# A graph layer on one core: the projection's constant row moved from matmuls of pass 3 into the rows that pass 2 stores, with rings of four for the scattered sums

## The chip, the cores and the metric

One core of one Trainium2 chip runs the whole program. The metric is the device time in microseconds (us) of one execution; where runs are compared, the median of them. TensorE is PE (its weight loads PEld), VectorE DVE, ScalarE ACT, GpSimd POOL, and SyncE SP, which here only issues DMAs.

## What is computed

50,000 nodes with 256 features, 25,000 edges. A layernorm of x feeds a two-layer graph convolution and a linear attention with a gate; both are added to x, and the sum goes through a layernorm and a feed-forward product in logarithms. Cut to what matters here:

```
xn  = layernorm(x)
h1  = 0.9*(A(xn W1) + b1) + 0.1*xn                 # A: edges, with self-loops
gnn = 0.9*(A(h1 W2) + b2) + 0.1*h1
k   = softmax over the nodes of (xn Wk);  ctx = k^T v per head
gate= sigmoid(gelu(xn Wg1 + bg1) Wg2 + bg2)
mix = (xn Wq ctx * gate) Wproj + bproj
x2  = x + gnn + mix
out = x2 + ffn(layernorm(x2))
```

All terms of x2 that depend on neither node nor edge are one row of 256 numbers, `c_row` = 0.9 b2 + 0.09 b1 + bproj.

## The kernel before, in words

Nodes are taken in 98 tiles of 512 (128 partitions, 4 rows each); every pass handles one tile per step, and 256 edges (two columns of 128) go with each tile. After a setup there are four passes, each a block of its own with a barrier behind it. Every engine has its own program, written out by hand, and engines wait for each other by semaphores; `walk` runs a step for each tile, and `a.ahead(k)` is the tile k steps on. Buffers are rings of two (index `a.b`) or four (`a.u`). `after(engine, s, t - 3)` waits until tiles up to t - 4 have done s, so it is the wait of a ring of four; with `t - 1` it is that of a ring of two.

- Pass 1 (`g_`) normalizes, stores the transposed tile and two products.
- Pass 2 (`k_`) makes the keys and the softmax sums and does the first layer's edges. Its PE step: `keys` (12 matmuls into pK), `exp_sums` of the tile before, `edge_sums`, `exp_rows`. ACT's step: `exps` (of pK), `base` of the next tile, `take_sums` (L1132: pC to the buffer `comb`), `take_exps`, `first_parts`, `first_of_messages`. POOL's step: `scatters` of the tile before (two indirect DMAs that add `comb` into h1_d), `gathers` three tiles ahead, then three small copies (`of_roots` two, `of_edges` one). A scatter may only start when the scatter before it has landed (L909), since both may add to one row.
- `base` in pass 2 writes the second layer's initial rows: xb = x * scale + shift, rows 0 and 1 of a tile on ACT (L1090), rows 2 and 3 on DVE (L948). SP stores xb into agg2_d (L862) and behind it, in the same queue, issues the loads of a tile three ahead: xTf (L845), drow (L848), xt (L852).
- Pass 3 (`m_`) does attention output, gate, projection and the second layer's edges. In `projection`, PE puts `c_row` into each half of pZ by one matmul of `ones` with `c_parts` (512 columns, L1412) and adds the products onto it. POOL scatters `comb` into agg2_d (L1254), again one behind the other.
- Pass 4 (`f_`) adds agg2_d and zb_d, and does the feed-forward part.

`take_sums` of tile t waits for the scatter that last read the same buffer of `comb`:

```
after(act, scattered, 32 * (a.t - 1))
a_.activation(comb[a.b][:, :, 0:D], pC[:, :, :], ACT.Copy).then_inc(comb_r, 1)
```

## Time and profile before

| what | value |
|---|---|
| median of 3 runs (lowest, highest) | 3238.07 us (3236.35, 3238.24) |
| the profiled execution: its time, its span | 3238.8 us, 3237.1 us |
| setup and pass 1, until about | 840 us |
| pass 2, 840 to 1668 us | 828 us |
| pass 3, 1668 to 2592 us | 924 us |
| pass 4, 2592 to 3237 us | 645 us |
| busy over the span: PE, DVE, ACT, POOL | 94%, 84%, 71%, 69% |
| mean granted TensorE clock | 0.981 |

The span goes from the first to the last instruction of the profiled execution. The passes follow one another, so each has its own bound, and the busy shares above are means over all of them. The groups of the profile named `k_` are of pass 2, `m_` of pass 3. In the timeline a DMA's row is the time in which it is issued, not that of its transfer.

### The profile page before, as it was taken

The numbers are of one execution on the slowest core, as the hardware profiler recorded it, in microseconds if no ns is written. First come the engines' busy times: TensorE is split into PE (matmuls) and PEld (weight loads), VectorE is DVE, ScalarE is ACT, GpSimd is POOL, SyncE is SP. The second block draws the span as 40 slices with busy tenths as digits, with TensorE's granted clock in tenths as the row PEclk, the third lists the DMA queues.
The fourth block names the chain that finished last, engine by engine and source line by source line (L and its number), as shares of the span: only waits on it lengthen the run. The fifth ranks groups of instructions, "written<-read, shape, count | busy, mean of one in ns | idle before, by whom it ended". The sixth has DMA issues, their size and how long they took to land. (4 is left out here: it accounts for less than half of the span.)

```text
span 3237.1 us, 66914 instructions
## 1 busy us (share of the span) xinstructions
PE 3049.8 (94%) x16330; PEld 2565.2 (79%) x16330; DVE 2721.3 (84%) x6957; ACT 2305.1 (71%) x4221; POOL 2243.4 (69%) x2580
## 2 busy tenths in 40 slices
PE   7869999999799999999979999999999979999998
PEld 4558888888688888888868888888888867777777
DVE  8979999999587777777758888888888779999997
ACT  0047777777577777777748888888888767777776
POOL 0037677777677787787757777777777667777776
PEclk9979999999899999999989999999999989999999
DMA  1049999999799999999979999999999767777775
GB/s 55 4 170 334 325 332 325 329 332 330 259 275 265 269 273 274 272 267 270 268 198 260 276 279 276 278 279 275 281 278 279 192 246 247 247 252 246 247 247 180
DMA packets 351014, 832.63 MB, mean 257 GB/s; under 512 B 46588, under 2 KB 174653, under 8 KB 350967
## 3 DMA queue, kind: packets, MB, share of 16 engines
q1 hardware_dynamic: 269431, 727.56, 65.2%
q0 software_dynamic: 81536, 104.53, 18.1%
q8 instruction: 19, 0.31, 0.0%
q14 instruction: 28, 0.23, 0.0%
HBM read 468.45 MB, written 363.47 MB: 257 GB/s over the span
## 5 line engine op out<-in xcount | busy, mean ns | idle before, releaser
L1589 POOL TENSOR_TENSOR f_x2b<-f_x,ffnb_row 128x256 f32<-128x256 f32 x392 | 357.4, 941 | 134.5 <-issue 72.1
L1254 POOL DMA_INDIRECT agg_d<-m_comb,m_rowi x196 | 319.4, 1630 | 145.6 <-DMA agg_d<-m_comb,m_rowi 58.2
L609 POOL TENSOR_TENSOR g_roots<-g_ve,minus_half 128x8 f32<-128x8 f32 x98 | 187.3, 1912 | 327.0 <-DVE g_ve L686 327.0
L915 POOL DMA_INDIRECT h_d<-k_comb,k_rowi x196 | 314.8, 1606 | 124.5 <-ACT k_comb L1132 38.7
L1046 PE MATMUL k_pG<-k_xt,k_en 128*128 128x257 f32 x1568 | 362.9, 383 | 22.1 <-ACT k_en L1126 21.1
L1687 PE MATMUL f_pA<-wabsT,f_absx 128*128 128x256 f32 x1568 | 370.1, 379 | 0.0
L1046 PEld LDWEIGHTS k_pG<-k_xt,k_en 128*128 128x128 f32 x1568 | 291.8, 189 | 88.8 <-ACT k_en L1126 33.8
L1687 PEld LDWEIGHTS f_pA<-wabsT,f_absx 128*128 128x128 f32 x1568 | 297.3, 190 | 41.7
L207 PE MATMUL g_pPQ<-wpq_hi,g_xTh 128*128 128x512 f32 x784 | 315.6, 403 | 0.0
L207 PE MATMUL g_pPQ<-wpq_hi,g_xTl 128*128 128x512 f32 x784 | 309.2, 394 | 0.0
L207 PE MATMUL g_pPQ<-wpq_lo,g_xTh 128*128 128x512 f32 x784 | 307.1, 392 | 0.0
L892 POOL DMA_INDIRECT k_xg<-q_d,k_info x196 | 262.3, 1338 | 59.5 <-issue 47.3
L795 ACT ACTIVATE g_qs<-g_pPQ,g_dv 128x256 f32<-128x256 f32 x392 | 184.6, 471 | 123.7 <-PE g_pPQ L207 123.3
L776 ACT ACTIVATE g_xn<-g_xt,g_roots 128x255 f32<-128x255 f32 x392 | 231.7, 592 | 53.5 <-DVE g_r L700 53.1
L1237 POOL DMA_INDIRECT m_xg<-h_d,m_info x196 | 214.4, 1094 | 60.1 <-issue 60.1
L643 POOL DMA_INDIRECT g_dvd<-dinv_d,g_info x196 | 196.0, 1000 | 48.0 <-issue 44.2
L977 DVE TENSOR_REDUCE k_blkmax<-k_pK 128x2 f32<-128x1024 f32 x98 | 120.0, 1224 | 125.4 <-PE k_pK L207 125.4
L207 PE MATMUL m_pZ<-wproj_hi,m_yTh 128*128 128x256 f32 x784 | 219.6, 280 | 0.0
L207 PE MATMUL m_pZ<-wproj_hi,m_yTl 128*128 128x256 f32 x784 | 219.2, 280 | 0.0
L207 PE MATMUL m_pZ<-wproj_lo,m_yTh 128*128 128x256 f32 x784 | 219.1, 279 | 0.0
L1704 ACT ACTIVATE f_xf<-f_x,f_nmr,f_rstd 128x256 f32<-128x256 f32 x392 | 203.2, 600 | 20.5 <-DVE f_nmr L1634 20.5
L1332 DVE SCALAR_TENSOR_TENSOR m_yT<-m_gT,m_pO 128x1024 f32<-128x1024 f32 x98 | 119.6, 1220 | 108.3 <-issue 107.8
(275 smaller groups left out, 9661.9 us busy)
## 6 DMA issues: line engine op xcount, KB each, us to landing
h_d<-g_h SPq DMA_DIRECT2D x98, 528.0 KB, 4.5
m_h<-h_d SPq DMA_DIRECT2D x98, 528.0 KB, 6.1
g_xt<-in_x SPq DMA_DIRECT2D x98, 512.0 KB, 6.0
xT_d<-g_xTf SPq DMA_DIRECT2D x98, 512.0 KB, 6.6
q_d<-g_qs SPq DMA_DIRECT2D x98, 512.0 KB, 4.5
k_xTf<-xT_d SPq DMA_DIRECT2D x98, 512.0 KB
k_xt<-in_x SPq DMA_DIRECT2D x98, 512.0 KB
agg_d<-k_xb SPq DMA_DIRECT2D x98, 512.0 KB, 5.3
```

The costliest lines, as they stand in the source:

```text
L207: last = te.matmul(result, left(k, l), right(k, r), start=start and k == 0 and n == 0, stop=stop and k == 1 and n == len(PASSES) - 1)
L609: pool.tensor_tensor(roots[a.u][:, 0:2 * ROWS], ve[a.u][:, :], minus_half[:, :], ALU.pow).then_inc(root_r, 1)
L643: pool.indirect_dma_start(dvd[a.u][:, c:c + 1], None, dinv_d[:, :], where).then_inc(dvd_in[a.b], 16)
L776: done = a_.activation(xn[a.b][:, r, 0:D - 1], xt[a.u][:, r, 0:D - 1], ACT.Identity, bias=roots[a.u][:, 2 * ROWS + r:2 * ROWS + r + 1], sc ...
L892: pool.indirect_dma_start(xg[a.u][:, c, :], None, q_d[:, :], where).then_inc(g_in[a.u], 16)
L915: pool.indirect_dma_start(h1_d[:, :], where, comb[a.b][:, c, :], None, compute_op=ALU.add).then_inc(scattered, 16)
L1046: last = te.matmul(pG[:, c, 0:D + 1], en[a.b][:, r, c * P:(c + 1) * P], xt[a.u][:, r, :], start=r == 0, stop=r == ROWS - 1)
L1237: pool.indirect_dma_start(xg[a.u][:, c, :], None, h1_d[:, :], where).then_inc(g_in[a.u], 16)
L1254: pool.indirect_dma_start(agg2_d[:, :], where, comb[a.b][:, c, :], None, compute_op=ALU.add).then_inc(scattered, 16)
L1589: last = pool.tensor_tensor(x2b[a.b][:, r, :], x2[a.u][:, r, :], ffnb_row[:, :], ALU.add)
L1687: last = te.matmul(halves(pA)[:, r, :], absx[a.b][:, k, r * P:(r + 1) * P], wabsT[:, k, :], start=False, stop=r % 2 == 1 and k == 1)
L1704: last = a_.activation(xf[a.b][:, r, :], x2[a.u][:, r, :], ACT.Identity, bias=nmr[a.u][:, r:r + 1], scale=rstd[a.u][:, r:r + 1])
```

## The change

1. `c_row` is no longer split into `c_parts` in setup; it stays in SBUF for the whole program. Pass 3's two matmuls with `ones` per tile go, and each product there starts its own sum.
2. In pass 2 ACT writes all four rows of xb (rows 0 and 1 of tile t+2 at the end of step t, rows 2 and 3 of tile t+1 behind `exps`). DVE then adds `c_row` to the whole tile in one instruction of 128x1024, and only then may SP store it.
3. `comb` becomes a ring of four in pass 2 and in pass 3.
4. POOL's step in pass 2: the copy of the roots comes first, ahead of the scatters; the copy of the divisors (`std`) comes behind the gathers and for a tile two ahead, with a semaphore of its own that PE's `exp_sums` waits for.
5. Two semaphores that only count (`carried_pool`, `carried_dve`) become one.

```
-        c_parts, e_parts = (sb(n, [P, 2, D], f32r) for n in ("c_parts", "e_parts"))
+        e_parts, c_row = sb("e_parts", [P, 2, D], f32r), sb("c_row", [P, D])
...
-            comb = ring2("comb", 2, [P, 2, HW])
+            comb = ring2("comb", 4, [P, 2, HW])
...
 # pass 2, SP
-                    sp.wait_ge(xb0_r, a.t + 1)
-                    sp.wait_ge(xb1_r, a.t + 1)
+                    sp.wait_ge(xb_r, a.t + 1)
                     sp.dma_start(tile_rows(agg2_d, a.t), flat(xb[a.b])).then_inc(tile_out[a.b], 16)
...
 # pass 2, POOL
-                    after(pool, xb0_r, a.t - 3)
-                    after(pool, xb1_r, a.t - 3)
+                    after(pool, xs_r, a.t - 3)
+                    after(pool, en_r, a.t - 3)
+                    pool_waits_done(pool)
+                    pool.tensor_copy(roots[a.u][:, :], of_pair(st_all, a.t)).then_inc(roots_r, 1)
+
+                def of_divisors(a):
...
                     after(pool, g_p, a.t - 3)
                     pool_waits_done(pool)
-                    pool.tensor_copy(roots[a.u][:, :], of_pair(st_all, a.t))
-                    pool.tensor_copy(xt[a.u][:, :, D], of_pair(std_all, a.t)).then_inc(roots_r, 1)
+                    pool.tensor_copy(xt[a.u][:, :, D], of_pair(std_all, a.t)).then_inc(std_r, 1)
...
-                        pool.indirect_dma_start(h1_d[:, :], where, comb[a.b][:, c, :], None, compute_op=ALU.add).then_inc(scattered, 16)
+                        pool.indirect_dma_start(h1_d[:, :], where, comb[a.u][:, c, :], None, compute_op=ALU.add).then_inc(scattered, 16)
...
                 def step(a):
+                    of_roots(a.ahead(3))
                     scatters(a.ahead(-1))
                     gathers(a.ahead(3))
-                    of_roots(a.ahead(3))
+                    of_divisors(a.ahead(2))
                     of_edges(a.ahead(4))
...
 # pass 2, DVE
-                    for r in DVE_ROWS:
-                        last = v.tensor_scalar(xb[a.b][:, r, :], xt[a.u][:, r, 0:D], roots[a.u][:, ROWS + r:ROWS + r + 1],
-                                               roots[a.u][:, 2 * ROWS + r:2 * ROWS + r + 1], ALU.mult, ALU.add)
-                    last.then_inc(xb1_r, 1)
+                    dve.wait_ge(xs_r, a.t + 1)
+                    every_row = c_row[:, :].rearrange("p (a n) -> p a n", a=1).broadcast_to([P, ROWS, D])
+                    v.tensor_tensor(xb[a.b][:, :, :], xb[a.b][:, :, :], every_row, ALU.add).then_inc(xb_r, 1)
...
 # pass 2, ACT
-                    after(act, scattered, 32 * (a.t - 1))
-                    a_.activation(comb[a.b][:, :, 0:D], pC[:, :, :], ACT.Copy).then_inc(comb_r, 1)
+                    after(act, scattered, 32 * (a.t - 3))
+                    a_.activation(comb[a.u][:, :, 0:D], pC[:, :, :], ACT.Copy).then_inc(comb_r, 1)
                 def step(a):
                     exps(a)
-                    base(a.ahead(1))
+                    base(a.ahead(1), (2, 3))
                     take_sums(a)
                     take_exps(a)
                     first_parts(a.ahead(2))
                     first_of_messages(a.ahead(1))
+                    base(a.ahead(2), (0, 1))
...
 # pass 3, PE
-                    te.matmul(pZ[:, half, :], ones[:, :], c_parts[:, :, :].rearrange("p a n -> p (a n)"), start=True, stop=False)
                     for r in (2 * half, 2 * half + 1):
-                        last = product(te, halves(pZ)[:, r, :], rows_of(parts, r), whole(wproj_s), False, r % 2 == 1)
+                        last = product(te, halves(pZ)[:, r, :], rows_of(parts, r), whole(wproj_s), True, True)
```

In pass 3 `take_sums` and `comb` change as in pass 2.

One step of ACT in pass 2 before (k_eT is `exps`, k_xb `base`, k_en `take_exps`, k_xTh `first_parts`, k_msg_hi `first_of_messages`):

```order
L1116 ACTIVATE k_eT<-k_pK,k_negmax 128x512 [waits g_r,eT_p,max_r]
L1116 ACTIVATE k_eT<-k_pK,k_negmax 128x512
L1117 ACTIVATE k_alpha<-k_drop 128x2
L1090 ACTIVATE k_xb<-k_xt,k_roots 128x256 [waits k_tile_out1,k_roots_r,k_x_in3]
L1090 ACTIVATE k_xb<-k_xt,k_roots 128x256
L1132 ACTIVATE k_comb<-k_pC 128x2x256 [waits k_scattered,k_comb_p]
L1126 ACTIVATE k_en<-k_pE,k_roots 128x256 [waits g_p,eT_p]
L1099 ACTIVATE k_xTh<-k_xTf 128x1024 [waits k_p,k_x_in0]
L1108 ACTIVATE k_msg_hi<-k_xg,k_info 128x256 [waits k_comb_p,k_info_r,k_g_in3]
```

and the same step now:

```order
L1111 ACTIVATE k_eT<-k_pK,k_negmax 128x512 [waits g_r,eT_p,max_r]
L1111 ACTIVATE k_eT<-k_pK,k_negmax 128x512
L1112 ACTIVATE k_alpha<-k_drop 128x2
L1084 ACTIVATE k_xb<-k_xt,k_roots 128x256 x2
L1127 ACTIVATE k_comb<-k_pC 128x2x256 [waits k_comb_p]
L1121 ACTIVATE k_en<-k_pE,k_roots 128x256 [waits g_p,eT_p]
L1094 ACTIVATE k_xTh<-k_xTf 128x1024 [waits k_p,k_x_in0]
L1103 ACTIVATE k_msg_hi<-k_xg,k_info 128x256 [waits k_comb_p,k_info_r,k_g_in3]
L1084 ACTIVATE k_xb<-k_xt,k_roots 128x256 [waits k_tile_out0,k_roots_r,k_x_in0]
L1084 ACTIVATE k_xb<-k_xt,k_roots 128x256
```

Two rows of xb are added behind the messages, so ahead of the next step's `exps`. (This is an early step: the wait of `comb` for the scatters is not there yet.)

One step of POOL in pass 2 before, and now, behind it:

```order
L915 DMA h_d<-k_comb,k_rowi 50432x264 [waits k_comb_r,k_scattered,k_row_r]
L915 DMA h_d<-k_comb,k_rowi 50432x264
L892 DMA k_xg<-q_d,k_info 128x256 [waits k_info_r,k_mlo_r]
L892 DMA k_xg<-q_d,k_info 128x256
L901 COPY k_roots<-st_all 128x12 [waits g_p,k_xb0_r,k_xb1_r]
L903 COPY k_xt<-std_all 128x4
L882 COPY k_info<-info_all 128x8 [waits k_row_r,k_mlo_r]
```

```order
L888 COPY k_roots<-st_all 128x12 [waits k_xs_r,en_r]
L908 DMA h_d<-k_comb,k_rowi 50432x264 [waits k_comb_r,k_scattered,k_row_r]
L908 DMA h_d<-k_comb,k_rowi 50432x264
L880 DMA k_xg<-q_d,k_info 128x256 [waits k_info_r,k_mlo_r]
L880 DMA k_xg<-q_d,k_info 128x256
L896 COPY k_xt<-std_all 128x4 [waits g_p]
L870 COPY k_info<-info_all 128x8 [waits k_row_r,k_mlo_r]
```

The same seven instructions stand in another order; the wait of the scatter for the scatter before it stays.

## Rows read from the trace of the kernel before

**Rows 1.** Stretches of pass 2 and pass 3: us, busy by engine, clock, DMA share, GB/s

```profile
840.00:1668.00 828.00, 790.66 (x4116) 671.97 (x4116) 639.97 (x1963) 599.78 (x1275) 638.57 (x689) 0.99 0.93 265
1668.00:2592.00 924.00, 901.33 (x5312) 793.48 (x5312) 759.42 (x1186) 747.73 (x1275) 692.75 (x687) 0.98 0.94 267
```

**Rows 2.** Waits of ACT, whole run: us in total, times, longest

```profile
ACT k_comb L1132 <- DMA h_d<-k_comb,k_rowi: 163.1, 88, 3.0
```

**Rows 3.** All instructions of line 915: duration, first and last start

```profile
L915 POOL DMA_INDIRECT h_d<-k_comb,k_rowi x196: 1543/1596/1784, 861.2 to 1666.5; - x196
```

**Rows 4.** Timeline of POOL in pass 2: start, us, instruction, idle before and releaser

```profile
1346.49 1.63 POOL L915 DMA_INDIRECT h_d<-k_comb,k_rowi  x1 [1.07 <-DMA h_d<-k_comb,k_rowi]
...
1352.68 0.99 POOL L892 DMA_INDIRECT k_xg<-q_d,k_info  x1 [0.30 <-issue]
...
1355.30 1.63 POOL L915 DMA_INDIRECT h_d<-k_comb,k_rowi  x1 [1.15 <-ACT k_comb L1132]
...
1359.12 1.99 POOL L892 DMA_INDIRECT k_xg<-q_d,k_info  x1 [0.30 <-DVE k_msg_lo L996]
...
1363.01 1.63 POOL L915 DMA_INDIRECT h_d<-k_comb,k_rowi  x1 [0.16 <-POOL k_info L882]
```

**Rows 5.** Timeline of ACT in the same stretch

```profile
1354.37 0.60 ACT L1132 ACTIVATE k_comb<-k_pC 128x512 f32<-128x512 f32 x1 [2.43 <-DMA h_d<-k_comb,k_rowi]
...
1358.03 1.28 ACT L1116 ACTIVATE k_eT<-k_pK,k_negmax 128x512 f32<-128x512 f32 x2
...
1359.27 1.12 ACT L1090 ACTIVATE k_xb<-k_xt,k_roots 128x256 f32<-128x256 f32 x2
1361.35 0.60 ACT L1132 ACTIVATE k_comb<-k_pC 128x512 f32<-128x512 f32 x1 [0.96 <-DMA h_d<-k_comb,k_rowi]
...
1364.24 0.52 ACT L1108 ACTIVATE k_msg_hi<-k_xg,k_info 128x256 fp32r<-128x256 f32 x1
```

**Rows 6.** Timeline of DVE in the same stretch

```profile
1358.99 1.22 DVE L989 TENSOR_TENSOR k_xTl<-k_xTf,k_xTh 128x1024 fp32r<-128x1024 f32 x1
...
1361.05 0.73 DVE L948 TENSOR_SCALAR k_xb<-k_xt,k_roots 128x256 f32<-128x256 f32 x2
```

**Rows 7.** Timeline of SP in the same stretch: stores of xb

```profile
1345.20 0.37 SPq L862 DMA_DIRECT2D agg_d<-k_xb  x1
...
1353.40 0.37 SPq L862 DMA_DIRECT2D agg_d<-k_xb  x1
```

**Rows 8.** Timeline of ACT early in pass 2

```profile
876.88 0.60 ACT L1132 ACTIVATE k_comb<-k_pC 128x512 f32<-128x512 f32 x1
...
884.74 0.60 ACT L1132 ACTIVATE k_comb<-k_pC 128x512 f32<-128x512 f32 x1
```

**Rows 9.** Timeline of POOL early in pass 2, the longest step

```profile
923.68 1.63 POOL L915 DMA_INDIRECT h_d<-k_comb,k_rowi  x1 [3.15 <-DMA h_d<-k_comb,k_rowi]
...
934.02 1.63 POOL L915 DMA_INDIRECT h_d<-k_comb,k_rowi  x1 [2.54 <-ACT k_comb L1132]
```

**Rows 10.** Timeline of SP in that step

```profile
925.18 0.36 SPq L862 DMA_DIRECT2D agg_d<-k_xb  x1
```

**Rows 11.** DMA issues of the page: KB or count, us to landing

```profile
k_xg<-q_d,k_info POOLq DMA_INDIRECT x196, 5.4
```

**Rows 12.** Timeline of PE in pass 3

```profile
2106.29 0.39 PE L1412 MATMUL m_pZ<-c_parts,ones 128*128 128x512 f32 x1
2106.52 0.28 PE L207 MATMUL m_pZ<-wproj_hi,m_yTh 128*128 128x256 f32 x1
```

**Rows 13.** Timeline of POOL in pass 3

```profile
2099.07 1.63 POOL L1254 DMA_INDIRECT agg_d<-m_comb,m_rowi  x1 [1.71 <-DMA agg_d<-m_comb,m_rowi]
...
2107.47 1.63 POOL L1254 DMA_INDIRECT agg_d<-m_comb,m_rowi  x1 [0.68 <-issue]
```

**Rows 14.** Waits of POOL, whole run: us in total, times, longest

```profile
POOL agg_d L1254 <- DMA agg_d<-m_comb,m_rowi: 58.2, 43, 2.2
```

**Rows 15.** All instructions of line 1412: duration, first and last start

```profile
L1412 PE MATMUL m_pZ<-c_parts,ones x196: 389/394/628, 1707.4 to 2585.6; 128*128 128x512 f32 x196
```

More of the change, by code:

```diff
@@ L848, in load_tile @@
                         sp.dma_start(drow[a.u][:, :], piece.rearrange("(a n) -> a n", a=1).partition_broadcast(P)).then_inc(x_in[a.u], 16)
-                        after(sp, xb0_r, a.t - 3)
-                        after(sp, xb1_r, a.t - 3)
+                        after(sp, xs_r, a.t - 3)
                         after(sp, g_p, a.t - 3)
@@ L924, in _ @@
                     of_edges(At(0, u))
-                for b in range(2):
+                for b in range(4):
                     pool.memset(comb[b][:, :, :], 0.0)
@@ L932, in _ @@
                     of_roots(At(0, u))
+                for u in range(2):
+                    of_divisors(At(0, u))
                 walk(pool, step)
@@ L1042, in exp_sums @@
                     pe.wait_ge(en_r, a.t + 1)
+                    pe.wait_ge(std_r, a.t + 1)
                     after(pe, g_r, a.t)
@@ L1081, in _, with base @@
                 a_ = nc.scalar
-                def base(a):
+                def base(a, rows):
                     if not a.live():
                         return
-                    act.wait_ge(x_in[a.u], 48 * (a.i + 1))
-                    act.wait_ge(roots_r, a.t + 1)
-                    after(act, tile_out[a.b], 16 * a.uses())
-                    for r in ACT_ROWS:
+                    if 0 in rows:
+                        act.wait_ge(x_in[a.u], 48 * (a.i + 1))
+                        act.wait_ge(roots_r, a.t + 1)
+                        after(act, tile_out[a.b], 16 * a.uses())
+                    for r in rows:
                         last = a_.activation(xb[a.b][:, r, :], xt[a.u][:, r, 0:D], ACT.Identity,
                                              bias=roots[a.u][:, 2 * ROWS + r:2 * ROWS + r + 1], scale=roots[a.u][:, ROWS + r:ROWS + r + 1])
-                    last.then_inc(xb0_r, 1)
+                    if ROWS - 1 in rows:
+                        last.then_inc(xs_r, 1)
                 def first_parts(a):
@@ L1140, in step @@
                     first_of_messages(a.ahead(1))
+                    base(a.ahead(2), (0, 1))
                 first_parts(At(0, 0))
                 first_of_messages(At(0, 0))
-                base(At(0, 0))
+                base(At(0, 0), range(ROWS))
                 first_parts(At(0, 1))
+                base(At(0, 1), (0, 1))
                 act.wait_ge(init, 1)
@@ L1253, in scatters @@
                         where = bass.IndirectOffsetOnAxis(rowi[a.u][:, c:c + 1], 0)
-                        pool.indirect_dma_start(agg2_d[:, :], where, comb[a.b][:, c, :], None, compute_op=ALU.add).then_inc(scattered, 16)
+                        pool.indirect_dma_start(agg2_d[:, :], where, comb[a.u][:, c, :], None, compute_op=ALU.add).then_inc(scattered, 16)
                 def of_degrees(a):
@@ L1496, in take_sums @@
                     act.wait_ge(comb_p, a.t + 1)
-                    after(act, scattered, 32 * (a.t - 1))
-                    a_.activation(comb[a.b][:, :, :], pC[:, :, :], ACT.Copy).then_inc(comb_r, 1)
+                    after(act, scattered, 32 * (a.t - 3))
+                    a_.activation(comb[a.u][:, :, :], pC[:, :, :], ACT.Copy).then_inc(comb_r, 1)
                 def step(a):
```

33 lines of the change are left out of this document (11 added, 22 removed).

## The prediction

> **What bounds the kernel now.** I read the passes apart first, since each has its own bound. The table of stretches gives pass 2 828 us and pass 3 924 us; PE is busy 790.66 us of the one and 901.33 us of the other, and the DMA engines' share is 0.93 and 0.94 [rows 1]. So both look bound by PE with little else free. The waits and the timeline say otherwise for pass 2.
>
> In pass 2 ACT waits before `comb` in 88 of 98 tiles, 163.1 us in all, and what it waits for is always a scatter's landing [rows 2]. In the timeline a scatter starts at 1346.49 [rows 4]; its landing lets `comb` start at 1354.37, 7.88 us later [rows 5]; the next scatter starts at 1355.30 [rows 4], 0.93 us behind that. That one lands after 6.05 us, at 1361.35 [rows 5], and the third starts at 1363.01 [rows 4], 7.71 us behind the second, straight behind POOL's own last copy (idle 0.16). So a step is the longer of two: landing and some 0.9 us, or POOL's own step of 7.7 us. From the first scatter at 861.2 to the last at 1666.5, less the 1.9 us by which a scatter's second half (the last start listed) follows its first, 97 steps take 803.4 us, 8.28 us each [rows 3]. Early in the pass, while the ring still gave, `comb` came every 7.86 us (876.88 to 884.74) [rows 8]. So PE and ACT can do a tile in 7.9 us, and the chain of scatters, each waiting for the one before, holds them at 8.28.
>
> In pass 3 PE runs without gaps: the row of the constant starts at 1707.4 first and 2585.6 last [rows 15], about 9.03 us per tile. The scatter chain is close behind. A scatter that did not wait for a landing came 8.40 us after the last one [rows 13]; in 43 tiles POOL did wait for the landing, 58.2 us together [rows 14], 0.59 us per tile over all 98. Left to itself this chain would need about 8.40 + 0.59 = 8.99 us per tile.
>
> **The change, part by part.**
>
> *Pass 3, the two matmuls.* From the start of the constant's matmul to that of the next is 0.23 us (2106.29 to 2106.52) [rows 12]; the 0.39 us of the row overlaps its neighbour. Two per tile: 0.46 us, 98 tiles: 45 us if PE stays the bound, at 8.57 us per tile. If the scatters' landings stay as they are, the chain takes over at 8.99 and the gain is 0.04 x 98 = 4 us. These are the two ends. I take a chain of 8.70, so (9.03 - 8.70) x 98 = 32 us. It lies nearer to the first end for two reasons: 8.40 without a landing wait is below 8.57, and a scatter that starts later behind SP's store and loads lands sooner (the pair in pass 2 below), which is what happens to it when PE's step shortens. What is late next is thus the landing of agg2_d's scatters.
>
> *Rings of four.* The wait of 163.1 us goes, but it isn't on the path: `comb` of 1354.37 is read by the scatter after next, so it was done a step early, and the scatter's own wait for the one before stays. What the ring gives is that ACT and PE may run further ahead of POOL, and that ends soon: the gather issued at 1352.68 [rows 4] lands 5.4 us later [rows 11], at about 1358.1, and its messages are made at 1364.24 [rows 5]. There are 6.1 us in hand, less than one tile; then ACT waits for gathers instead of scatters. Since the pass ends with its last scatter, I put this at nothing, between a gain of 6 us and nothing. In pass 3 the ring costs nothing and lets the chain lag behind PE without stopping it.
>
> *Pass 2, the base rows.* ACT gets two more rows, 1.12 us per tile by the row for two [rows 5]. Its 599.78 us [rows 1] are 6.1 per tile, then 7.2 of 8.28: covered by the waits that were 2.43 and 0.96 us [rows 5]. DVE's two instructions of 0.73 us become one like L989's 128x1024, 1.22 us [rows 6]: 6.9 + 0.5 = 7.4 us per tile, covered too. If the chain of scatters fell to 7.9, ACT's cover would be 0.7 us and still hold.
>
> What isn't covered is when the store goes out. The two added rows stand ahead of `exps`, so everything behind it on ACT is up to 1.1 us later, and DVE's addition, which now waits for ACT, is 0.5 us longer. With what ACT waits now taken off, I estimate that xb's store is issued 0.9 us later against the scatter (0.5 to 1.6). SP's loads of xTf and drow stand behind the store in its queue and move too. The timeline has what this does to a landing: with the store 1.29 us ahead of the scatter (1345.20 [rows 7] against 1346.49) it took 7.88 us, with the store 1.90 us ahead (1353.40 [rows 7] against 1355.30) 6.05. Early in the pass one store came 1.50 us behind (925.18 [rows 10] against 923.68), and that step took 10.34 us (923.68 to 934.02) [rows 9], the longest. So a later store lengthens the step. The upper end is the step with the later store in steady state, 1346.49 to 1355.30 = 8.81 us, 0.53 above the mean: 52 us over the pass. The lower end is nothing. A long step puts the next scatter later and the store ahead of it again, so most is given back: I take 0.15 us per tile, nearer to nothing, 15 us.
>
> *POOL's order.* The same seven instructions; the roots' copy ahead of the scatter falls into the wait for the landing. Its new wait, for `take_exps` of the tile before, was over long ago, since POOL runs a step behind. PE's new wait for the divisors is for a copy made two tiles ahead. Nothing. Setup loses a few short DVE instructions on the path, and the start of pass 2 gains two memsets on POOL; together nothing. The merged semaphore is never waited for.
>
> *Sum*, against the profiled execution's 3238.8 us: + 15 - 32 = 3221.8. The median of the runs is 0.7 us below that execution, so the forecast is **3221 us**.
>
> **The rivals.**
>
> *The ring does what it says* (0.08). If the scatter's wait for the scatter before cost nothing once ACT is free, pass 2 would go at 7.86: (8.28 - 7.86) x 98 = 41 us, and pass 3 gives its 45: 3152 us. For it: ACT's wait is the longest in the pass. Against it: the scatter starts 0.93 us behind a landing, not behind `comb`.
>
> *The chain takes all* (0.17). Pass 3 moves to 8.99, a gain of 4, and pass 2 loses some 5: 3239 us. For it: the DMA share of 0.94; a step that is shorter for PE means the same bytes in less time.
>
> *Slower: the late store* (0.20). Pass 2's step goes to 8.81 for good, + 52, pass 3 gives 25: 3265 us. It decides from 0.33 us per tile on (32 / 98), where pass 2 takes what pass 3 gives. For it: the pair of stores and the step of 10.34 us. Against it: the giving back from one step to the next, visible as 8.81 followed by 7.71.
>
> *Slower: the addition holds POOL* (0.05). A gather that started at 1359.12, while DVE's L989 with two inputs from SBUF ran from 1358.99 to 1360.21 [rows 6], took 1.99 us; one at 1352.68 took 0.99 [rows 4]. The new addition reads two SBUF inputs for 1.22 us, and would meet POOL's copies ahead of a scatter. With idle times of 1.07, 1.15 and 0.16 us before the three scatters, 1.22 us more would cost 0.15, 0.07 and 1.06, on average 0.43 per tile or 42 us: 3248 us. The Trainium skill (SBUF — State Buffer, section "Who interferes with whom") states that such a DVE instruction and a GpSimd one that reads SBUF block each other, whichever comes second; by that rule, the trace agrees for the gather.
>
> **How the numbers follow.** The forecast's case (0.50) has a range of its own of 3200 to 3235. A measurement of this kernel can tell some 0.2%, 6.5 us, from no change, so faster means below 3231.6. Of the first case 0.47 lies there, with the first rival 0.55; within 0.2% lie the rest of it and nearly all of the second rival, 0.19; slower 0.26. The range reaches from 3188, where pass 3 gives its 45 and pass 2 a few us instead of taking 15, to 3262, most of the way to the late store; the first rival and the worse part of the third are left out, some 0.2.
>
> **What would show it.** In pass 2, ACT's wait for the scatter gone and one for the gather (k_xg) ahead of the messages in its place; scatters 8.3 to 8.5 us apart; the store issued at about the scatter's start. If scatters come every 7.9 us, I have the bound of pass 2 wrong. In pass 3, PE's step 8.6 to 8.8 us, with PE's first waits or a scatter tail at the end, and more of POOL's waits on landings. If PE's step is 8.57 and the pass ends with PE, the chain was no limit. If pass 2 takes over 860 us, the store is the cause to look for first.

## The result and the profile after

The changed kernel takes 3253.91 us (median of 21 runs, 3232.58 to 3276.54); the kernel before takes 3238.24 us beside it (21 runs, 3232.13 to 3244.26). The ratio is 1.0049, 95% interval [1.0031, 1.0068]: slower by 0.5%. Besides the median, the spread is new: 44 us where before's runs spread by 12. Measured again among the experiments it gave 3258.95 us, ratio 1.0056 [1.0026, 1.0087], 3242.84 to 3286.43. The execution profiled here, of 3237.89 us, is one of its short ones.

Four measures recur. A pass lasts from its first instruction to the first of the next. A landing is the time from the start of a scatter's first half to the last event on its semaphore. The store's time is that of the issue of `xb`'s store nearest to a scatter, against that scatter's start (minus is ahead), averaged over tiles 10 to 91. The lag is the time from the start of `comb` to that of its scatter. All four are worked out from every tile of a trace; the rows show single cases.

Stretches of passes 2 and 3 of the changed kernel (columns as in [rows 1]: PE, PEld, DVE, ACT, POOL, clock, DMA share, GB/s):

```profile
840.00:1693.00 853.00, 795.90 (x4116) 683.15 (x4116) 684.17 (x1864) 698.61 (x1471) 666.09 (x690) 0.97 0.93 257
1693.00:2591.00 898.00, 876.14 (x5116) 767.95 (x5116) 758.32 (x1186) 737.97 (x1275) 660.79 (x686) 0.99 0.96 275
```

Pass 2 went from 837.7 to 853.5 us, pass 3 from 914.5 to 897.6: what one loses the other gives, in this execution. (The 828 and 924 us of before put the border at 1668 us; pass 3's first instruction comes at 1677.4.) Lines and waits of the changed kernel:

```profile
L908 POOL DMA_INDIRECT h_d<-k_comb,k_rowi x196: 1543/1629/2667, 864.0 to 1682.3; - x196
L1251 POOL DMA_INDIRECT agg_d<-m_comb,m_rowi x196: 1546/1627/2600, 1714.6 to 2579.7; - x196
...
ACT k_comb L1127 <- DMA h_d<-k_comb,k_rowi: 2.6, 12, 0.2
ACT k_msg_hi L1103 <- DMA k_xg<-q_d,k_info: 88.4, 56, 5.0
POOL agg_d L1251 <- DMA agg_d<-m_comb,m_rowi: 95.5, 57, 4.3
ACT m_msg_hi L1470 <- DVE m_c L1284: 64.1, 96, 6.4
```

Scatters of pass 2 come every 8.42 us, worked out as from [rows 3] (8.28). ACT's wait for a landing is gone (163.1 us in [rows 2]) and one for the gather stands in its place, as forecast. The sum of the 98 landings of pass 2 rose by 20 us, from 707 to 727; the times from a landing to the next scatter gave back 7 (mean 1.05 before, 0.98 after), and the first scatter comes 3 us later in the pass: together the pass's 16. The lag went from some 9 us to some 18, two tiles. The store's time went from 1.51 us ahead of the scatter to 0.62, and it wanders (standard deviation 1.05 against 0.46). First halves of scatters (POOL) and stores of `xb` (SP) in one stretch of pass 2:

```profile
1313.55 1.74 POOL L908 DMA_INDIRECT h_d<-k_comb,k_rowi  x1 [0.87 <-DMA h_d<-k_comb,k_rowi]
...
1322.12 1.63 POOL L908 DMA_INDIRECT h_d<-k_comb,k_rowi  x1 [0.17 <-issue]
...
1330.64 1.63 POOL L908 DMA_INDIRECT h_d<-k_comb,k_rowi  x1 [0.37 <-issue]
...
1338.64 1.63 POOL L908 DMA_INDIRECT h_d<-k_comb,k_rowi  x1 [0.45 <-issue]
```

```profile
1313.97 0.37 SPq L850 DMA_DIRECT2D agg_d<-k_xb  x1
...
1321.46 0.37 SPq L850 DMA_DIRECT2D agg_d<-k_xb  x1
...
1329.12 0.37 SPq L850 DMA_DIRECT2D agg_d<-k_xb  x1
```

With the store 0.42 us behind the scatter the step took 8.57 us, with it 0.66 ahead 8.52, with it 1.52 ahead 8.00. Over tiles 10 to 91 landings took 7.18 us on average with the store 0.5 to 1.5 us ahead (48 tiles) and 8.74 with it as far behind (5).

In pass 3 PE's step fell from 9.05 to 8.83 us, not to 8.57, from the first tiles on. PE's rows do not show what holds it: they count it as busy throughout, here at 8.83 and in e8 below, with the same matmuls, at 8.59. DVE and ACT show why. One tile of DVE, then of ACT:

```profile
2103.43 1.22 DVE L1329 SCALAR_TENSOR_TENSOR m_yT<-m_gT,m_pO 128x1024 f32<-128x1024 f32 x1 [0.89 <-issue]
2104.57 0.68 DVE L1342 TENSOR_TENSOR m_zb<-m_own,m_pZ 128x512 f32<-128x512 f32 x1
2105.17 0.68 DVE L1318 TENSOR_TENSOR m_hpre<-m_pH,m_hscale 128x512 f32<-128x512 f32 x1
...
2107.31 0.69 DVE L1323 TENSOR_TENSOR m_hid_s<-m_hid,m_hid_s 64x512 fp32r<-64x512 f32 x1 [0.22 <-ACT m_hid_s L1501]
2108.03 0.69 DVE L1342 TENSOR_TENSOR m_zb<-m_own,m_pZ 128x512 f32<-128x512 f32 x1
2108.63 0.15 DVE L1284 TENSOR_TENSOR m_c<-m_info,m_xg 128x2 f32<-128x2 f32 x1
...
2112.26 1.22 DVE L1329 SCALAR_TENSOR_TENSOR m_yT<-m_gT,m_pO 128x1024 f32<-128x1024 f32 x1 [0.89 <-issue]
```

```profile
2105.88 0.73 ACT L1498 ACTIVATE m_hid<-m_hpre,h_col 128x512 f32<-128x512 f32 x1
2106.64 0.63 ACT L1501 ACTIVATE m_hid_s<-m_hid 128x512 fp32r<-128x512 f32 x1
...
2108.82 0.91 ACT L1470 ACTIVATE m_msg_hi<-m_xg,m_c 128x256 fp32r<-128x256 f32 x2 [0.60 <-DVE m_c L1284]
2109.64 0.90 ACT L1488 ACTIVATE m_own<-m_h,m_dd 128x256 f32<-128x256 f32 x2
2110.44 0.58 ACT L1494 ACTIVATE m_comb<-m_pC 128x512 f32<-128x512 f32 x1
2110.91 1.25 ACT L1509 ACTIVATE m_gT<-m_pGt,bg2c 128x512 f32<-128x512 f32 x2
```

Read it as a loop: `yT`, `zb`, `hpre` on DVE, `hid` and `hid_s` on ACT, `hid_s`, `zb`, `m_c` on DVE, `msg_hi`, `own`, `comb`, `gT` on ACT, and the next `yT`: 2112.26 - 2103.43 = 8.83 us, with no gap of note but the hand-overs and ACT's 0.60 us ahead of `msg_hi`, where it waits for `m_c`. Beside it the DMA engines have no time left (they stood at 0.97 and 276 GB/s here before):

```profile
2000.00:2250.00 250.00, 250.00 (x1472) 219.71 (x1471) 217.63 (x340) 212.40 (x367) 191.79 (x197) 1.00 1.00 285
```

So three things have nearly one step: the loop 8.83, the DMA engines, and the scatters, which still come every 8.90 here and fall behind from tile 78 on.

### The profile page after: what moved, and what is told of

Its sections match the earlier page's. It is cut to its first block and busy times, and to the rows that moved or that the text cites. A ratio compares the mean times of both kernels' runs of the same rounds, so it can differ in the third digit from the quotient of the medians.

```text
span 3235.9 us, 66445 instructions
## 1 busy us (share of the span) xinstructions
PE 3031.1 (94%) x16134; PEld 2551.2 (79%) x16134; DVE 2764.4 (85%) x6854; ACT 2394.7 (74%) x4417; POOL 2240.0 (69%) x2582
## 3 DMA queue, kind: packets, MB, share of 16 engines
q0 software_dynamic: 81536, 104.53, 16.9%
## 5 line engine op out<-in xcount | busy, mean ns | idle before, releaser
L1251 POOL DMA_INDIRECT agg_d<-m_comb,m_rowi x196 | 331.7, 1693 | 163.1 <-DMA agg_d<-m_comb,m_rowi 95.5
L908 POOL DMA_INDIRECT h_d<-k_comb,k_rowi x196 | 321.8, 1642 | 109.2 <-DMA h_d<-k_comb,k_rowi 50.4
L880 POOL DMA_INDIRECT k_xg<-q_d,k_info x196 | 245.4, 1252 | 59.4 <-issue 58.5
L1084 ACT ACTIVATE k_xb<-k_xt,k_roots 128x256 f32<-128x256 f32 x392 | 212.5, 594 | 0.0
L1708 ACT ACTIVATE f_absx<-f_pX 128x1024 f32<-128x1024 f32 x98 | 100.3, 1024 | 149.1 <-PE f_pX L201 149.1
```

Source lines behind the costliest of these rows:

```text
L880: pool.indirect_dma_start(xg[a.u][:, c, :], None, q_d[:, :], where).then_inc(g_in[a.u], 16)
L908: pool.indirect_dma_start(h1_d[:, :], where, comb[a.u][:, c, :], None, compute_op=ALU.add).then_inc(scattered, 16)
L1084: last = a_.activation(xb[a.b][:, r, :], xt[a.u][:, r, 0:D], ACT.Identity, bias=roots[a.u][:, 2 * ROWS + r:2 * ROWS + r + 1], scale=roots[ ...
L1251: pool.indirect_dma_start(agg2_d[:, :], where, comb[a.u][:, c, :], None, compute_op=ALU.add).then_inc(scattered, 16)
```

## The experiments

Theory: in pass 2 a landing is the longer, the later the store (with the loads that SP issues behind it) goes out against the scatter, and both the ring and the base rows move it there; in pass 3 the loop stands at 8.83, and where the DMA engines are full the scatters can fall behind and hold the pass at 9.07 or more. Rivals: the ring does nothing and the base rows all; PE or the scatters' own pace bounds pass 3. Times in us; pass lengths, landings and stores are of the one profiled execution. The kernel before, measured anew beside each group of runs, has medians from 3235.9 to 3242.6, so medians of different rows compare no closer than that; the ratios below are against the kernel before beside the run:

| run | median | runs | pass 2 | pass 3 | mean landing, pass 2 / 3 | store against scatter |
|---|---|---|---|---|---|---|
| before | 3238.2 | 3232 to 3244 | 837.7 | 914.5 | 7.22 / 7.85 | -1.51 |
| changed | 3253.9 | 3233 to 3277 | 853.5 | 897.6 | 7.42 / 7.81 | -0.62 |
| e12, changed again | 3259.0 | 3243 to 3286 | 875.3 | 918.6 | 7.60 / 7.97 | -0.29 |
| e1 | 3230.4 | 3217 to 3242 | 842.6 | 891.1 | 7.26 / 7.73 | -1.52 |
| e2 | 3270.2 | 3268 to 3278 | 867.1 | 914.6 | 7.59 / 7.82 | -0.45 |
| e3 | 3246.7 | 3234 to 3272 | 853.1 | 896.1 | 7.30 / 7.78 | -1.09 |
| e4 | 3272.9 | 3269 to 3276 | 865.1 | 916.8 | 7.51 / 7.89 | -0.50 |
| e5 | 3284.7 | 3283 to 3291 | 881.2 | 914.6 | 7.71 / 7.87 | -0.14 |
| e8 | 3245.6 | 3207 to 3284 | 881.3 | 869.3 | 7.64 / 7.41 | -0.20 |
| e10 | 3235.4 | 3231 to 3237 | 829.8 | 914.5 | 7.16 / 7.84 | -1.96 |
| e16 | 3217.1 | 3213 to 3221 | 839.9 | 893.3 | 7.20 / 7.48 | -1.51 |

### The change taken apart

**e1**, from before, in pass 3's `projection`:

```
-                    te.matmul(pZ[:, half, :], ones[:, :], c_parts[:, :, :].rearrange("p a n -> p (a n)"), start=True, stop=False)
...
-                        last = product(te, halves(pZ)[:, r, :], rows_of(parts, r), whole(wproj_s), False, r % 2 == 1)
+                        last = product(te, halves(pZ)[:, r, :], rows_of(parts, r), whole(wproj_s), True, True)
```

> The kernel before with only pass 3's two matmuls of the constant left out (the constant row is then missing from the output); pass 2, POOL's order and the rings of two are as before. Theory A (pass 3 ends at a loop of DVE and ACT of 8.83 us, so the two matmuls are worth 9.05 - 8.83): pass 3 17 to 20 us shorter, PE's step 8.83 to 8.87, the whole 3219 to 3222. Theory B (PE is the bound, as the prediction's upper end had it): step 8.57, pass 3 45 us shorter, 3193. Theory C (the scatters take over at 8.99, the second rival): pass 3 4 us shorter, 3234.

Pass 3 took 891.1 us, 23 less, and PE's step was 8.83: theory A, with a little more. Yet the median was 3230.35, ratio 0.9976 [0.9956, 0.9996], and the ten runs lie between 3216.5 and 3242.1. The 25 us between the ends would be what 98 tiles at 9.07 instead of 8.81 take; no slow execution of e1 was profiled.

**e2**, from before, in pass 2 and alike in pass 3 (with `comb[a.u]` for `comb[a.b]`):

```
-            comb = ring2("comb", 2, [P, 2, HW])
+            comb = ring2("comb", 4, [P, 2, HW])
...
-                    after(act, scattered, 32 * (a.t - 1))
+                    after(act, scattered, 32 * (a.t - 3))
```

> The kernel before with the rings of comb at four in passes 2 and 3 and nothing else of the change. Theory A (the ring only moves ACT's wait from the scatters to the gathers): both passes within 5 us of before, 3233 to 3243, ACT's wait before comb gone and one before the messages in its place. Theory B (the ring lets ACT run ahead, what ACT and SP issue falls at another time against the scatter, and landings get longer): pass 2 8 to 30 us longer, 3246 to 3268.

```profile
L915 POOL DMA_INDIRECT h_d<-k_comb,k_rowi x196: 1543/1626/2437, 862.7 to 1696.3; - x196
```

Theory B. The ratio is 1.0109 [1.0092, 1.0126], and pass 2 is 29 us longer, nearly the whole loss; landings sum to 744 us instead of 707. Pass 3 is as before. The ring alone costs more than the whole change. That it works by moving the store and not by itself can be read from single tiles: with the store 0.5 to 1.5 us ahead a landing took 7.20 us in e2 (33 tiles) and 7.55 in before (44), with it 1.5 to 2.5 ahead 7.09 (6) and 6.97 (36). What the ring adds is tiles with the store later than that, 39 of 82 in e2 and none in before: 7.99 us within 0.5 of the scatter (22), 8.57 with it 0.5 to 1.5 behind (16).

**e3**, from the change: the same lines back, in both passes. 

> The changed kernel with the rings of comb back at two in both passes: POOL's order, the base rows and pass 3's matmuls as changed. Theory A (the base rows and the later store lengthen pass 2, the ring does not): pass 2 about 850 to 870 us as in the changed kernel, the whole 3235 to 3260. Theory B (the ring is what lengthens pass 2): pass 2 back at about 838, pass 3 at 898, the whole 3218 to 3224.

Theory A: pass 2 853.1 us, the ratio 1.0038 [1.0010, 1.0066]. The base rows and POOL's new order cost 15 us without the ring, with the store 0.42 us later than before; 8.5 of the 15 are longer landings, some 4 the times from a landing to the next scatter, 3 pass ahead of the first scatter. The two costs don't quite add up: 15 and 29 alone; with both, 16, 27, 38 and 44 (changed, e4, e12 and e8, which have the same code in pass 2), 31 on average.

**e12**, the changed kernel unaltered. 

> The changed kernel as it is, once more, to see in which pass its runs of 3232 to 3277 differ. Theory A (both passes can lose the step of the scatters against the rest and stay in the slower one): a run of 3250 or more shows pass 2 at 860 or more, or pass 3 at 905 to 920 with scatters 9.0 us apart. Theory B (the spread is elsewhere): passes 2 and 3 within 3 us of 853 and 898, the difference in passes 0, 1 or 4.

```profile
L908 POOL DMA_INDIRECT h_d<-k_comb,k_rowi x196: 1543/1628/3048, 863.7 to 1704.1; - x196
L1251 POOL DMA_INDIRECT agg_d<-m_comb,m_rowi x196: 1545/1627/2632, 1736.6 to 2622.5; - x196
...
2000.00:2250.00 250.00, 241.91 (x1415) 211.60 (x1414) 209.28 (x326) 204.53 (x353) 190.73 (x194) 0.99 0.97 274
```

Theory A. This execution took 3281.02 us, 43 more than the one above, and 22 lie in pass 2, 21 in pass 3. In pass 3 the lag is some 2 us in the first tiles, 4.9, 6.5 and 7.6 in tiles 14 to 16 and then about 10, and the scatters set the pace: 9.11 us over the pass. In the profile of the result that happened at tile 78. At the slower pace the DMA share is 0.97, not 1.00: the transfers wait for the scatters now.

### The late store

**e5**, from before, in DVE's step of pass 2:

```
-                    base(a.ahead(1))
                     alike(a.ahead(1))
+                    base(a.ahead(1))
```

> The kernel before with one edit: in pass 2 DVE makes its two base rows behind the row comparison (alike) instead of ahead of it, so that the store of xb goes out some 1.5 us later in the step; rings of two, POOL's order, ACT's rows and the bytes moved are as before. Theory A (a landing is the longer, the later the store and the loads behind it go out against the scatter: over the runs so far 7.0 us with the store 1.5 to 2.5 us ahead, 7.5 with it 0.5 to 1.5 ahead, 8.0 at the scatter, 8.6 behind it): mean landing 7.5 to 7.9 instead of 7.25, pass 2 20 to 55 us longer, the whole 3255 to 3295. Theory B (the rings and POOL's order matter, not the store): within 5 us of before.

Theory A. The ratio is 1.0147 [1.0128, 1.0167], pass 2 43.5 us longer, landings 756 us in sum. Scatters and stores of the run:

```profile
1303.07 1.63 POOL L915 DMA_INDIRECT h_d<-k_comb,k_rowi  x1 [1.38 <-DMA h_d<-k_comb,k_rowi]
...
1311.29 1.75 POOL L915 DMA_INDIRECT h_d<-k_comb,k_rowi  x1 [0.48 <-issue]
...
1320.74 1.63 POOL L915 DMA_INDIRECT h_d<-k_comb,k_rowi  x1 [1.87 <-ACT k_comb L1132]
...
1328.60 1.69 POOL L915 DMA_INDIRECT h_d<-k_comb,k_rowi  x1 [0.30 <-issue]
...
1337.75 1.63 POOL L915 DMA_INDIRECT h_d<-k_comb,k_rowi  x1 [2.40 <-DMA h_d<-k_comb,k_rowi]
```

```profile
1302.64 0.37 SPq L862 DMA_DIRECT2D agg_d<-k_xb  x1
...
1311.79 0.37 SPq L862 DMA_DIRECT2D agg_d<-k_xb  x1
...
1319.83 0.37 SPq L862 DMA_DIRECT2D agg_d<-k_xb  x1
...
1329.23 0.37 SPq L862 DMA_DIRECT2D agg_d<-k_xb  x1
```

The store is 0.43 us ahead, 0.50 behind, 0.91 ahead, 0.63 behind; the steps are 8.22, 9.45, 7.86, 9.15. Over tiles 10 to 91 the correlation of the store's time with the landing is 0.94: 7.03 us on average with the store 0.5 to 1.5 us ahead, 7.85 within 0.5 of the scatter, 8.87 with it 0.5 to 1.5 behind.

**e10**, from before, in the same step:

```
                     running_max(a)
+                    base(a.ahead(1))
...
-                    base(a.ahead(1))
```

> The kernel before with the opposite of the run with the late store: DVE makes its two base rows second in its step, behind the running maximum, instead of fifth; nothing else. Theory A: the store goes out 2 to 2.5 us ahead of the scatter instead of 1.5, mean landing 6.7 to 7.1 instead of 7.25, pass 2 10 to 37 us shorter (7.9 per tile is what PE and the DMA engines need), the whole 3201 to 3229. Theory B: within 5 us of before.

Theory A in sign, less in size: ratio 0.9980 [0.9971, 0.9990], pass 2 8 us shorter, the store 0.45 us earlier. Of the 8 us, 5 are landings. It is the only version that computes everything and beats both kernels, by 0.2%.

**e11**, the same on e2. 

> The kernel before with rings of four and with DVE's base rows second in its step. Theory A (the ring cost 29 us in pass 2 only because it moved the store from 1.5 us ahead of the scatter to 0.45): with the store early again pass 2 is 820 to 842 and the whole 3215 to 3243. Theory B (the ring itself, by more bytes in flight, lengthens the landings): pass 2 still 855 to 870, the whole 3255 to 3273.

The median is 3276.03. The profiled execution of 3232.16 us has pass 2 at 826.7, as theory A; but the ten runs reach from 3226.86 to 3309.34, six of them above 3274. In the profiled one the store is 2.49 us ahead and the lag mostly 3 us, so ACT did not run ahead. In which pass the long executions lose was not profiled; pass 3 is e2's code, whose four runs lie within 10 us, so it is probably pass 2. The reading that with the ring of four nothing holds the store in its place, so that the same code can run at either pace, fits, but is argued and not shown here.

**e6** and **e7**, from the change and from e3, in the steps of ACT and of DVE:

```
-                    base(a.ahead(1), (2, 3))
...
-                    base(a.ahead(2), (0, 1))
+                    base(a.ahead(2), range(ROWS))
...
+                    base(a.ahead(1))
                     running_max(a)
...
-                    base(a.ahead(1))
```

> The changed kernel with xb a step earlier in pass 2: ACT makes all four rows at the end of its step, DVE adds the constant first in its step instead of fifth, so the store goes out 4 to 5 us earlier; rings of four. Theory A (late store): mean landing 6.5 to 7.2, pass 2 815 to 842 instead of 853 to 865, the whole 3205 to 3235. Theory B (the rings of four and the full DMA engines lengthen the landing, wherever the store stands): pass 2 850 to 870 and the whole as the changed kernel, 3240 to 3270.

> The same earlier store with the rings of comb at two in both passes. Theory A (late store, with the ring only a second way of moving the store): within 10 us of the run with rings of four and the early store. Theory B (the ring itself matters): 15 us or more below it, 3215 to 3230.

Both missed, 3510.89 and 3535.94 us, since the edit makes a loop of its own. Wait of DVE in e6:

```profile
DVE k_xb L942 <- ACT k_xb L1084: 399.4, 98, 6.7
```

The addition stands ahead of `running_max` and waits for ACT's rows of the step before, so ACT's `exps` waits too: a loop of 11.2 us. One thing is of use: with the store 4.8 us behind the scatter and time to spare, landings took 5.86 us, so a store as late as that did not lengthen them.

**e9**, as e6, with DVE's `base(a.ahead(1))` behind `running_max(a)`. 

> The changed kernel with the earlier store made without the loop of the last try: ACT makes all four rows at the end of its step, for the tile after next, and DVE adds the constant as second in its step, behind the running maximum; rings of four. Nothing now waits that did not before, and the store goes out 3 to 4 us earlier in the step. Theory A (late store): mean landing 6.6 to 7.2, pass 2 815 to 842, the whole 3205 to 3232. Theory B (full DMA engines and rings of four decide, wherever the store stands): pass 2 850 to 880, the whole 3235 to 3275.

Neither: 3324.20 us, and `comb` comes every 9.3 us from the first tiles, while landings are still 5.9 us there. The bound is a loop in the step itself: DVE's addition waits for ACT's four rows, `msg_lo` behind it ends at 897.90, and PE's edge sums, which need it, start at 898.01 after 1.16 us idle, with the next keys behind them; from one running maximum to the next, 893.41 to 902.67, that is 9.26 us. PE's wait in all:

```profile
PEld k_pC L1050 <- issue: 151.3, 97, 4.3
```

**e13**, from e3, in DVE's step:

```
+                    base(a.ahead(1))
                     add_sums(a.ahead(-1))
-                    base(a.ahead(1))
```

> The changed kernel with rings of two (the run e3: 3246.65, pass 2 853) and with DVE's addition of the constant ahead of add_sums in pass 2 instead of behind it, so that the store does not wait for PE's exp_sums; ACT's rows stay where they are. Theory A (the store's time decides): the store goes out 1.7 to 2.5 us ahead of the scatter instead of 1.1, mean landing 6.9 to 7.2, pass 2 825 to 843, the whole 3208 to 3232. Theory B (the two added rows on ACT and the longer DVE step decide): pass 2 850 to 860, the whole as e3.

Neither: the store's mean time (-0.99) hardly moved, pass 2 is 847.7; 3244.26 us, ratio 1.0013 [0.9989, 1.0038]. The landings, 7.23, are before's; of the 10 us that are left against before, 3 pass ahead of the first scatter and some 6 between landings and next scatters. That the change's loss can be had back by the store's place alone is not shown.

### What bounds pass 3

**e4**, from the change, in DVE's step of pass 3:

```
+                    coefs(a.ahead(1))
                     rest_of_hidden(a)
                     join(a.ahead(-2), 1)
-                    coefs(a.ahead(1))
```

> The changed kernel with the coefficients of the messages (m_c) as the first instruction of DVE's step in pass 3 instead of the third. Theory A (pass 3 ends at the loop yT, zb, hpre, hid, m_c, msg_hi, own, comb, gT of DVE and ACT): ACT's wait for m_c of 0.60 us per tile goes, PE's step falls from 8.84 to 8.5 to 8.7, and pass 3 is 15 to 30 us shorter than the 898 of the changed kernel. Theory B (the scatters' chain or PE is the bound at 8.83): pass 3 within 4 us of 898. Pass 2 as in the changed kernel, 850 to 880.

Neither: 3272.87 us. ACT's wait for `m_c` is gone and the first tiles come every 8.1 to 8.7 us, so the loop was the bound; from tile 7 on the scatters lag and the pass goes at 9.07, longer than without the edit.

**e8**, from e4, in SP's `load_tile` of pass 3 (`row[:, 0:w]` as the source):

```
-                        sp.dma_start(hscale[a.u][:, :], ...
+                        w = TILE if a.fixed() else TILE // 8
+                        sp.dma_start(hscale[a.u][:, 0:w], ...
```

> The run with m_c first in DVE's step, with pass 3's broadcast of the scale row (hscale) cut from 512 to 64 columns in all tiles but the first and last few, so 224 KB of some 2.5 MB per tile are not moved (hid is then computed with old scales, and the output is not the reference's). Theory A (with the loop of DVE and ACT shortened, pass 3 was held at 9.0 by DMA engines with no time left, which makes scatters land late): mean landing 6.8 to 7.5 instead of 7.96, step 8.5 to 8.7, pass 3 840 to 860 us instead of 908. Theory B (the chain of scatters has its own pace, whatever else the DMA engines move): landing and pass 3 within 1% of that run.

```profile
L1252 POOL DMA_INDIRECT agg_d<-m_comb,m_rowi x196: 1545/1627/2647, 1742.8 to 2577.7; - x196
2000.00:2250.00 250.00, 250.00 (x1514) 221.90 (x1514) 223.44 (x349) 221.85 (x379) 192.32 (x205) 1.00 0.96 266
```

Theory A: the step is 8.59 to the end, landings 7.41 instead of 7.89, pass 3 869 us against 917. (The expectation's 908 ended with pass 3's last instruction; by that measure it is 866, a little above its 840 to 860.) The ten runs still reach from 3207 to 3284, and pass 2, the changed kernel's, took 881.3 us here: the spread comes from pass 2 as well, not from pass 3 alone.

**e16**, from e1: the same cut. 

> The run without pass 3's two matmuls (the constant row is missing from the output), with pass 3's broadcast of the scale row cut to 64 of 512 columns as before, so that the DMA engines have some 9% of their time left; pass 2 as in the kernel before, rings of two. Theory A (the loop of DVE and ACT sets 8.83 and the scatters only fall behind where the DMA engines are full): no run falls behind, all runs within 8 us of each other at 3210 to 3220, pass 3 888 to 893. Theory B (the scatters fall behind for another reason): runs spread over 20 us or more as without the cut, 3215 to 3242.

```profile
2000.00:2250.00 250.00, 250.00 (x1469) 219.12 (x1468) 217.82 (x340) 211.48 (x367) 199.55 (x198) 1.00 0.94 257
```

Theory A: 3217.12 us (3235.87 before beside it), runs within 8 us (only four), the step 8.83 with the DMA engines at 0.94, so the loop alone sets it. The four cases side by side:

| pass 3, us per tile | DMA as it is | `hscale` cut |
|---|---|---|
| loop as it is | 8.83 (changed up to tile 78, e1), 9.11 over the pass in e12 | 8.83 (e16) |
| loop shortened | 8.6, from tile 7 on over 9.0 (e4) | 8.59 (e8) |

**e14**, from e3, in SP's step of pass 3, and **e15**, the same with the edits of e13 and e4:

```
-                    load_sums(a.ahead(2))
+                    load_sums(a.ahead(1))
```

> The changed kernel with rings of two, and in pass 3 SP's load of h for the next tile instead of the one after (its wait for own is then long over, and it goes out behind the load of drow, some 2 us earlier against the scatter). Theory A (what goes out behind a scatter's start lengthens its landing): pass 3's mean landing 7.3 to 7.7 instead of 7.91, the step stays at 8.83 to the end, pass 3 888 to 896. Theory B (order within the step is of no account in pass 3, where the DMA engines have no time left): landing 7.8 to 8.0 and pass 3 as in the runs so far, 891 to 919. Pass 2 as in e3.

> Both of these, and m_c first in DVE's step in pass 3. Theory A: pass 2 as in e13 and pass 3 870 to 890, the whole 3190 to 3215, less than before and than the change. Theory B (with the loop shortened the DMA engines are full and the scatters fall behind, as in the run with m_c first alone): pass 3 900 to 910, the whole 3225 to 3245.

Both went the other way, 3284.58 and 3283.89 us: the load of `h` goes out earlier against the scatter than in e3, by 0.6 us in e14 (on average 0.42 us ahead of it) and 0.4 in e15, close behind SP's other loads, the scatters fall behind at tiles 15 and 5, and pass 3 takes 941 and 943 us. So "earlier is better" is no rule of pass 3; why the pace there is 9.3 stays open.

### Half of the change

**e17**, from e10, in DVE's `base` of pass 2 and in `projection` of pass 3:

```
-                    last.then_inc(xb1_r, 1)
+                    last.then_inc(xs_r, 1)
+                    dve.wait_ge(xs_r, a.t + 1)
+                    every_row = c_row[:, :].rearrange("p (a n) -> p a n", a=1).broadcast_to([P, 2, D])
+                    v.tensor_tensor(xb[a.b][:, 2:4, :], xb[a.b][:, 2:4, :], every_row, ALU.add).then_inc(xb1_r, 1)
...
+                    if half == 0:
+                        te.matmul(pZ[:, half, :], ones[:, :], c_parts[:, :, :].rearrange("p a n -> p (a n)"), start=True, stop=False)
```

> The run with before's two DVE base rows second in the step (3235.4), and half of the change: DVE adds the constant to these two rows in pass 2 (one instruction on 128x512, some 0.6 us), and pass 3 keeps the constant's matmul for the first half only; rings of two, ACT and POOL as before. Theory A (pass 3 needs only to get PE under the loop of 8.83, for which one matmul of 0.23 us is enough; the store, held by ACT's rows, goes out no later than in before): pass 2 828 to 842, pass 3 892 to 915 by whether the scatters stay with it, the median 3215 to 3235. Theory B (the longer DVE step makes the store late): pass 2 845 or more, 3235 or more.

Neither: 3278.15 us. Pass 2 took 881 with landings of 6.44, so scatters are not the bound. PE's edge sums wait, 98.9 us in all; the row names no releaser, but in one tile they start at 1401.44, and DVE's `msg_lo`, which they need and which now stands behind the longer base, ends at 1401.34:

```profile
PEld k_pC L1062 <- issue: 98.9, 97, 4.8
```

**e18**, from e17: `base(a.ahead(1))` fourth in DVE's step, between `rest` and `add_sums`. 

> As the run with half of the change, but DVE makes its two base rows and adds the constant to them as fourth in its step, behind the messages' rest and the keys' rest and ahead of add_sums, so that PE's edge sums do not wait for it. Theory A (the last run's step of 8.7 was the loop over the messages' rest, and the store is now some 1 us earlier than in before): pass 2 828 to 842, pass 3 892 to 915, the median 3212 to 3236. Theory B (any lengthening of DVE's step makes something in pass 2 late): pass 2 848 or more, the median 3240 or more.

Pass 2 took 842.7, the edge of theory A, pass 3 911.9 (the lag grew past 6 us at tile 36): 3244.94 us, ratio 1.0014 [1.0003, 1.0024], so the median is theory B's. The matmul's gain was there for a third of the pass.

## Why the prediction was wrong

The forecast was a gain, 3221 us; the kernel is slower, 3254 us, inside the range of 3188 to 3262 but on the other side of the kernel before. The step that failed first is the term for the rings, put at nothing: alone they cost 29 us in pass 2. The term for pass 3, 32 us, was about twice too large.

**"Rings of four ... I put this at nothing": wrong.** What it said of the wait was right: it moved to the gather and ACT gained no step, though it ran ahead by some 9 us and not 6.1. What it left out is that ACT's wait before `comb` held the store in its place. Each landing released ACT, ACT released the store, and the store stood 1.5 us ahead of the next scatter, give or take 0.46. With the ring nothing ties the two (0.45 us ahead, give or take 1.06, in e2), and in e2 the store stands behind the scatter or close to it in 39 of 82 tiles, where landings are longer: + 29 us in pass 2. The 88 waits of [rows 2] were priced as if they only cost time.

**The base rows, "15 us": the size came out, the mechanism in part, so some of it is luck.** e3 has + 15 us, but the store is 0.42 us later there and not 0.9, and the landings give only 8.5 of the 15; 3 us come ahead of the first scatter, where the prediction had nothing. The forecast 0.9 was met in the changed kernel (1.51 to 0.62 us ahead) by the ring and the rows together. That a later store lengthens the step is shown by e5, one instruction moved: 8.73 us per tile. This is near the upper end's 8.81, but with the store 0.14 us ahead on average, not 1.29. And "a long step puts ... the store ahead of it again, so most is given back" holds for single pairs only; in e5 the long and the short steps alternate and average 0.45 us more than before.

**"I take a chain of 8.70, so ... 32 us": wrong.** The step fell to 8.83, not 8.70, and by a bound that no term named: the loop of DVE and ACT, which the trace of before held already (DVE and ACT are busy 759 and 748 of 924 us [rows 1], so neither is the bound by itself, but the parts of one tile follow one another across the two, and early in the pass its `yT` came 8.82 to 8.92 us apart). It gave 17 us in the changed kernel and 23 in e1. PE's 8.57 was right: e8 ran at 8.59 once loop and transfers were out of the way.

**Two rivals were nearer than the forecast.** *The late store*, at 0.20, put the turn at 0.33 us per tile in pass 2. The four profiles of the changed kernel's pass 2 give 0.32 on average (31 us of 98 tiles), but what moves the store is the ring more than the rows (1.06 us in e2, 0.42 in e3). *The chain takes all*, at 0.17, had the mechanism of pass 3: scatters that fall behind can take its gain; they went at 9.11 us in e12, not 8.99, so the sign of pass 3 itself could turn (+ 4). Its evidence, the DMA share of 0.94, was read over the whole pass; in the middle of the pass it was 0.97 and 0.98 already, and the same bytes in 8.83 instead of 9.05 us leave nothing.

**"A scatter that starts later behind SP's store and loads lands sooner ... which is what happens to it when PE's step shortens"** was not borne out: with the same transfers in less time landings hardly shortened (7.85 before, 7.81 and 7.97 after, 7.73 in e1).

**The addition holds POOL, 0.05:** seen in single instructions, not as a price. One scatter of the changed kernel and the addition that began 0.06 us ahead of it:

```profile
1278.05 2.67 POOL L908 DMA_INDIRECT h_d<-k_comb,k_rowi  x1 [0.94 <-DMA h_d<-k_comb,k_rowi]
...
1277.99 1.22 DVE L942 TENSOR_TENSOR k_xb<-k_xb,c_row 128x1024 f32<-128x1024 f32 x1 [0.40 <-ACT k_xb L1084]
```

The scatter's row took 2.67 us instead of 1.63. All seven rows of L908 over 1.9 us overlap a long DVE instruction with two inputs from SBUF (this one or L981), together 5 us of the pass; from a landing to the next scatter it is 0.98 us, 1.05 before, where the prediction put 42 us in all. The Trainium skill (SBUF — State Buffer, section "Who interferes with whom") states that a DVE instruction with two SBUF inputs contends with a GpSimd one that reads SBUF; the trace agrees for these rows.

**A misread column.** The prediction's 6.9 us per tile of DVE is PEld's 671.97 us; DVE's 639.97 [rows 1] are 6.5, so 7.0 and not 7.4 with the addition (684.17 us in the profile after, 7.0). Nothing hung on it.

**The sum.** The profiled execution, 3237.9 us, lost 15.8 in pass 2 and gained 16.9 in pass 3. e12's, 3281.0, lost 37.6 and 4.1. The median lies between; how an execution of 3254 us splits, no profile here shows. But the four profiles of this pass 2 lose 31 us on average (forecast 15), and of eight profiles of pass 3 without the two matmuls (changed, e1, e3, e6, e7, e9, e12, e13) seven gain 14 to 25 and e12 loses 4, so a gain of 17 on average (forecast 32). + 31 - 17 is near the 16 us by which the medians differ. What decides when the scatters fall behind, the same kernel at tile 78 or at tile 15, stays open too.

## What to carry to other kernels

A wait can be what holds two streams in a good order: before taking it away, ask which transfers it keeps apart, and price it also by the landings that it protects. Where an engine, a loop across engines and the DMA engines all stand within 3% of the step (here 8.59, 8.83 and a share of 1.00), taking work from one gives only the distance to the next, so look for loops over several engines and for the DMA share in the steady middle of a pass. Read the spread of the runs as well as their median: a kernel whose runs spread by 44 us is not measured by one profile.

## What the runs showed of the hardware

The landing of a scatter with addition depends on what the other queue moves: 5.86 us in e6, 7.03 and 8.87 on average in e5 with SP's store 0.5 to 1.5 us ahead and as far behind. The Trainium skill (DMA: Bandwidth & Descriptors, section "Queues, rings and completion order") states that each DMA engine takes the queues that have work in turn, packet by packet; by that rule a scatter shares the engines with what SP has outstanding, and the trace agrees so far as landings go: 5.86 us in e6 with little beside them, 7.22 in the kernel before.

In pass 3's mix the 16 engines were full (share 1.00) at 284 to 286 GB/s, in the changed kernel, e1 and e3. TensorE's granted clock was 0.97 of full speed on average over pass 2 of the changed kernel and 0.96 in e12, beside PE's waits (0.99 before). e2 lost its 29 us with 1.00, the upper of the clock's two levels (2.4 GHz), from 900 to 1650 us, so the clock is not the cause; two of its stretches:

```profile
1200.00:1400.00 200.00, 187.79 (x976) 157.78 (x975) 154.25 (x469) 141.68 (x304) 143.13 (x164) 1.00 0.96 259
1400.00:1650.00 250.00, 234.27 (x1215) 196.39 (x1214) 189.90 (x572) 174.24 (x374) 180.19 (x200) 1.00 0.96 259
```
